# Mamba loop of a fused kernel: dt products with 64 rows each, and scalings, a copy and tap products at other places of the batch step

## The chip, the core and the metric

The kernel runs on one core of a Trainium2 chip. The core has five engines that run their own instruction streams and wait for each other through semaphores: TensorE (PE, matrix products and transposes into PSUM), VectorE (DVE), ScalarE (ACT), GpSimd (POOL) and SyncE (SP, which issues most DMAs). The metric is the device time of one execution in microseconds; the time before is the median of three runs.

## What is computed

The reference is a chain of two blocks: an attention with experts, and then four Mamba layers with a second expert stage. The change touches only the Mamba layers. Their input is one sequence of 512 tokens for each of 4 batches, 128 wide; the inner width is 256, the state has 16 entries per channel. Cut to what matters:

```python
def _mamba_layer(x, in_w, cw, cb, xp_w, dtw, dtb, A_log, D, ow):
    xi, z = jnp.split(jnp.einsum('bld,ed->ble', x, in_w), 2, axis=-1)
    xc = jax.nn.silu(causal_conv4(xi, cw) + cb)
    dt, Bm, Cm = jnp.split(jnp.einsum('bld,ed->ble', xc, xp_w), [DT_RANK, DT_RANK + D_STATE], axis=-1)
    delta = jax.nn.softplus(jnp.einsum('blr,dr->bld', dt, dtw) + dtb)
    # per token t: h = exp(delta_t * A) * h + (delta_t * u_t) * B_t ;  y_t = sum over states of h * C_t, and + u * D
    y = _selective_scan(xc, delta, -jnp.exp(A_log), Bm, Cm, D)
    return jnp.einsum('bld,od->blo', y * jax.nn.silu(z), ow)
```

DT_RANK is 8 and D_STATE is 16. The convolution is folded into the projection: four tap products per half of the channels, each on the input shifted by one token.

## The kernel before

The Mamba loop is one block with a hand-written instruction stream per engine. It runs 16 batch steps, `step(l, b)` for layer l and batch b. A step holds 32 units. A unit is 32 channels times 4 states on the 128 partitions, with 512 tokens along the free axis; `units[p] = (p // 8, p % 8)` gives the group of states k and the group of channels g. For each unit, in turn:

- ScalarE makes the decay, exp(dt x A) (`decay`, L2198), into one of 8 buffers (`DR`); decay p waits until scan p - 8 has been done.
- TensorE turns the scaled inputs of the unit into a PSUM bank by four transposes (`input_of`, L2008). There are three such banks (`dbx`), so the transposes of unit v wait for scan v - 3.
- VectorE runs the scan (`scan`, L2316), which needs both, into one of 8 buffers `hs`.
- GpSimd multiplies two units' results by C (`weigh`, L1885) into `hcm`, and TensorE folds four of them at a time into `y_bank` (`fold_quad`, L2024).

While step b scans its units, the engines also make ready the next batch n = b + 1, and their instructions stand between the units at fixed places. v, w, u and p are the unit on TensorE, ScalarE, VectorE and GpSimd after which a piece stands. In order:

- x's SiLU (`silu_xi`, L2122, two activations of which the first reads `slot[0]`) and z's SiLU (`silu_z`, L2127) at w = 1, with a table load ahead and one behind. Then TensorE projects x to dt, B and C (`x_proj`, L1960, at v = 0), and ScalarE copies that into `dbc` (`copy_dbc`, w = 3).
- `dt_proj` (L1972, L1973, v = 4): two products, one per half of the channels. Rows 0 to 72 of `dbc` hold dt at rows 0 to 7 and again at 64 to 71, with ones at rows 40 and 72 for the bias. The first product reads rows 0 to 63, the second rows 64 to 72. `turn_b` (L1967) turns B, and `copy_bt` (L2143) copies it.
- softplus on ScalarE (`abs_dt`, `exp_dt`, `log_dt`) and VectorE (`make_dt`, `make_du`, u = 9 to 11). du is dt x u; `copy_dt` brings dt to SBUF, from where SyncE spreads it through DRAM.
- TensorE turns du (`turn_du`, L1984, v = 16 and 18), ScalarE copies it (`copy_dut`, L2138), and then du is scaled by B, 16 pieces for each of four groups k. Group 0 is made by VectorE in four instructions (`scale_by_b`, L2307), which read the turned du in PSUM but start after ScalarE's copy. Groups 1 to 3 are shared by ScalarE (L2176) and GpSimd (L1874).
- the tap products for the batch after (`xi`, L1939): four for the half h = 1 and four for h = 0. The first for h = 0 waits until VectorE has done two of its four scalings, as it writes a PSUM bank (`slot[1]`) that these read.
- z's products (`z`, L1952) at v = 29, after the transposes of unit 29: h = 1 into `slot[2]`, then h = 0 into `slot[0]`, for which x's first SiLU must have read that bank.
- the end of the batch before: folds, `gate_y`, `out_proj` (L1996, v = 11, 12, into `slot[2]`, which the copy of B must have read), `copy_out`.

The first of a layer's steps also scales the diagonal of D and copies A's rows on ScalarE (`d_of_layer`, `a_of_layer`).

## Time and profile before

| | us |
|---|---|
| median of three runs | 1363.73 (1362.3 to 1366.82) |
| the profiled execution | 1364.82 |
| its span | 1363.0 |
| first scan of the Mamba loop to the last | 619.49 to 1346.2 |
| one step, scan 0 to scan 0 of the next batch (896.18 to 941.07) | 44.89 |

The profile is of one execution. Times in the trace are counted from the start of its span. A row of the timeline merges instructions of one kind that follow each other: when the first starts, how long until the last ends, what it is, how many, and in brackets the idle time of the engine ahead of it and what ended that. An instruction's duration runs until its result is written, and the next one of the same engine starts some 0.1 us before that, so what an instruction costs in a full stream is the distance from start to start. Each fp32 product or transpose shows as one or two matrix instructions.

### The profile page before, as it was taken

To read this page: it belongs to the slowest core of one execution; us is meant where nothing else is said; L and a number is where in the kernel's file an instruction comes from. 1 tells how busy PE (TensorE), PEld (TensorE's weight loads), DVE (VectorE), ACT (ScalarE), POOL (GpSimd) and SP (SyncE) were. 2 spreads that over 40 slices of the span, in tenths; PEclk is the share of its full clock that TensorE was granted. 3 is DMA by queue.
4 is the path that set the end of the run, shared out by engine and by line. 5 is a ranking of instruction groups with operands and counts; after the bars stand their busy time and mean duration, and the time that the engine had idled before them with its cause. 6 is when DMAs were issued, how large, how long until landed. Compare 5 with 4: busy or idle time off the path is not lost. (4 is left out here: it accounts for less than half of the span.)

```text
span 1363.0 us, 21785 instructions
## 1 busy us (share of the span) xinstructions
PE 1173.0 (86%) x6683; PEld 622.3 (46%) x6683; DVE 1106.9 (81%) x1571; ACT 1041.3 (76%) x1817; POOL 951.3 (70%) x857
## 2 busy tenths in 40 slices
PE   6377599999827999988999999999999999999776
PEld 4362134444414657744444444444445444444432
DVE  6865599999776332227999999999999999999995
ACT  4336599999733223348999999999999999999981
POOL 7661501111174452328999999999999999999995
PEclk9685699999966999998999999999999999999997
DMA  2032223333106402440444244414442444234410
GB/s 69 9 108 76 89 65 103 119 107 115 47 26 236 149 20 82 126 106 24 103 101 109 56 88 105 99 61 93 101 104 57 90 103 108 60 73 101 110 55 16
DMA packets 87846, 118.25 MB, mean 87 GB/s; under 512 B 17805, under 2 KB 49016, under 8 KB 87360
## 3 DMA queue, kind: packets, MB, share of 16 engines
q1 hardware_dynamic: 81472, 99.63, 28.3%
q0 software_dynamic: 6272, 17.38, 4.3%
q8 instruction: 49, 0.80, 0.3%
q14 instruction: 53, 0.43, 0.1%
HBM read 90.84 MB, written 26.92 MB: 86 GB/s over the span
## 5 line engine op out<-in xcount | busy, mean ns | idle before, releaser
L1885 POOL TENSOR_TENSOR hcm<-hs,Cc 128x1024 f32<-128x1024 f32 x256 | 602.7, 2378 | 15.3 <-issue 7.6
L2316 DVE TENSOR_TENSOR_SCAN hs<-decay,dbx 128x512 f32<-128x512 f32 x512 | 589.9, 1202 | 21.6 <-PE dbx L2008 14.0
L2198 ACT ACTIVATE decay<-dtr,a_cur 128x512 f32<-128x512 f32 x512 | 357.1, 720 | 5.1 <-DVE hs L2316 4.7
L2008 PEld LDWEIGHTS dbx<-ident_sb,scaled 128*128 128x128 f32 x2048 | 229.8, 142 | 270.4 <-issue 136.8
L2008 PE MATMUL dbx<-ident_sb,scaled 128*128 128x128 f32 x2048 | 303.4, 281 | 36.4 <-DVE hs L2316 33.6
L2176 ACT ACTIVATE scaled<-duT,BT 128x256 f32<-128x256 f32 x514 | 235.3, 504 | 0.1
L2024 PE MATMUL y_bank<-hcm,fold_sb 128*32 128x512 f32 x1024 | 138.2, 612 | 5.1 <-POOL hcm L1885 5.1
L920 ACT ACTIVATE ex<-tt 128x1024 f32<-128x1024 f32 x128 | 137.3, 1073 | 6.2 <-DVE tt L970 5.0
L1939 PE MATMUL slots<-XT,w_tap 128*128 128x512 f32 (+1 forms) x240 | 122.6, 597 | 20.1 <-DVE scaled L2307 18.9
L1874 POOL TENSOR_SCALAR scaled<-duT,BT 128x256 f32<-128x256 f32 x270 | 127.7, 488 | 14.2 <-ACT duT L2138 14.2
L969 DVE TENSOR_TENSOR tt<-bank_l,gt 128x512 f32<-128x512 f32 x128 | 87.5, 684 | 27.8 <-PE bank_l L813 21.1
L914 ACT ACTIVATE gt<-bank_d,dgh 128x512 f32<-128x512 f32 x128 | 90.1, 704 | 14.9 <-DMA b_mo<-in_b_mo 13.8
L970 DVE SCALAR_TENSOR_TENSOR tt<-bank_l,gt 128x512 f32<-128x512 f32 x128 | 87.1, 681 | 0.0
L853 PE MATMUL bank_pv<-ex,v_head 128*32 128x512 f32 x512 | 73.4, 649 | 9.2 <-issue 8.3
L2307 DVE TENSOR_TENSOR scaled<-slots,BT 128x1024 f32<-128x1024 f32 x60 | 71.9, 1199 | 0.3 <-ACT duT L2138 0.3
L742 POOL CAST weight_rows<-w_row 128x1 uint32 (+1 forms) x24 | 4.4, 185 | 82.6 <-PE bank_e L840 82.4
L1587 DVE TENSOR_TENSOR hid<-sil,u_bank 128x512 f32<-128x512 f32 x32 | 21.9, 687 | 46.0 <-ACT sil L1523 21.7
L1668 DVE TENSOR_TENSOR hid<-sil,u_bank 128x320 f32<-128x320 f32 x32 | 15.6, 488 | 52.0 <-ACT sil L1546 45.2
L736 POOL COPY dgh<-delta_gain_sb 128x1 f32<-128x1 f32 (+1 forms) x8 | 1.4, 182 | 75.5 <-PE bank_pv L853 54.1
L1415 POOL DMA_INDIRECT shares_of_tokens<-eo,to_u x18 | 17.2, 954 | 47.0 <-ACT eo L1567 43.4
L1523 ACT ACTIVATE sil<-g_bank 128x512 f32<-128x512 f32 x32 | 19.1, 597 | 39.5 <-PE u_bank L1441 32.6
L1939 PEld LDWEIGHTS slots<-XT,w_tap 128*128 128x128 f32 x240 | 36.7, 191 | 26.6 <-issue 26.6
(345 smaller groups left out, 1918.0 us busy)
## 6 DMA issues: line engine op xcount, KB each, us to landing
dtr<-dt_turn SPq DMA_DIRECT2D x60, 512.0 KB, 8.6
Cc<-bc_turn SPq DMA_DIRECT2D x256, 64.0 KB, 2.1
dt_turn<-dt SPq DMA_DIRECT2D x15, 512.0 KB, 2.8
conv_row<-in_conv_row SPq DMA_DIRECT2D x4, 512.0 KB, 6.1
shares_of_tokens<-zeros SPq DMA_DIRECT2D x2, 1024.0 KB, 9.8
w_rg<-in_w_rg SPq DMA_DIRECT2D x8, 256.0 KB
w_ru<-in_w_ru SPq DMA_DIRECT2D x8, 256.0 KB
w_rd<-in_w_rd SPq DMA_DIRECT2D x8, 256.0 KB
```

The source lines that it names most:

```text
L914: nc.scalar.activation(gt[:, st % RING, :], bank_d[st % 2][:, :], ACT.Tanh, scale=dgh[:, i:i + 1]).then_inc(s_G, 1)
L920: nc.scalar.activation(ex[:, (st // 4) % 2, st % 4, :, :], tt[:, st % RING, :, :], ACT.Exp).then_inc(s_E, 1)
L969: nc.vector.tensor_tensor(tt[:, st % RING, 0, :], bank_l[st % 2][:, 0, :], gt[:, st % RING, :], ALU.add)
L970: nc.vector.scalar_tensor_tensor(tt[:, st % RING, 1, :], bank_l[st % 2][:, 1, :], -1.0, gt[:, st % RING, :], ALU.mult, ALU.subtract).then_ ...
L1874: nc.gpsimd.tensor_scalar(scaled[:, buffer_of(l, n, k), kk, :, j, :], duT[:, n % 2, kk, :].rearrange("p (g c) -> p g c", c=32), BT[:, n % ...
L1885: nc.gpsimd.tensor_tensor(hcm[:, r - 1:r + 1, :], hs[:, p % HR - 1:p % HR + 1, :], Cc[:, k:k + 1, :].broadcast_to([P, 2, 512]), ALU.mult). ...
L1939: last = mm(dst[h][:, d:512], w_tap[:, 3 - d, P * h:P * h + P], XT[:, n % 4, 0:512 - d], start=(d == 0), stop=(d == 3))
L2008: last = nc.tensor.transpose(dbx[bank_of[p]][:, P * kk:P * kk + P], scaled[:, buffer_of(l, b, k), kk, g, :, :].rearrange("p j c -> p (j c) ...
L2024: last = mm(y_bank[h][32 * q:32 * q + 32, :], fold[:, :], hcm[:, ring_of(l, b, p + q), :], start=False, stop=(k == 3), tile_position=(0, 3 ...
L2176: nc.scalar.activation(scaled[:, buffer_of(l, n, k), kk, :, j, :], duT[:, n % 2, kk, :].rearrange("p (g c) -> p g c", c=32), ACT.Copy, sca ...
L2198: nc.scalar.activation(dec[:, p % DR, :], dtr[:, b % 2, g, :], ACT.Exp, scale=a_cur[:, 4 * g + k:4 * g + k + 1]).then_inc(s_dec, 1)
L2316: nc.vector.tensor_tensor_scan(hs[:, p % HR, :], dec[:, p % DR, :], dbx[bank_of[p]][:, :], 0.0, ALU.mult, ALU.add).then_inc(s_sc, 1)
```

## The change

- `dbc` and `w_dt` get 128 rows instead of 73, and VectorE clears rows 64 to 127 of `dbc` once, ahead of the loop. The second dt product reads 64 rows (64 to 127) instead of 9.
- ScalarE: two scalings (group 1, pieces 12 and 13) stand between x's SiLU and z's at w = 1 instead of at w = 2. The softplus parts stand one unit earlier (w = 7, 8, 9), `copy_bt` at w = 10 instead of 7, and `copy_dut` at w = 19 instead of 21.
- Two scalings (group 2, pieces 6 and 7) go from GpSimd at p = 5 to ScalarE at w = 8.
- VectorE's four scalings stand after scans 17, 19, 21, 23 instead of 20, 22, 24, 26.
- TensorE: the last tap product for h = 1 stands at v = 21 instead of 22, those for h = 0 at 23 to 26 instead of 24 to 27.

```diff
-            w_dt = sb(st5, "w_dt", [73, 256])
+            w_dt = sb(st5, "w_dt", [P, 256])
...
-            dbc = sb(st5, "dbc", [73, 512])
+            dbc = sb(st5, "dbc", [P, 512])
...
-                    own_scales = {1: (2, (2, 3)), 3: (2, (4, 5)), 5: (2, (6, 7))}
+                    own_scales = {1: (2, (2, 3)), 3: (2, (4, 5))}
...
-                        mm(slot[1][:, :], w_dt[64:73, P:2 * P], dbc[64:73, :], start=True, stop=True, tile_position=(64, 0)).then_inc(s_dtp, 1)
+                        mm(slot[1][:, :], w_dt[64:P, P:2 * P], dbc[64:P, :], start=True, stop=True, tile_position=(64, 0)).then_inc(s_dtp, 1)
...
                             if more(l, n + 1):
-                                if v in (17, 19, 20, 22):
-                                    xi(l, n + 1, 1, ((17, 19, 20, 22).index(v),))
-                                if v in (24, 25, 26, 27):
-                                    xi(l, n + 1, 0, ((24, 25, 26, 27).index(v),))
+                                if v in (17, 19, 20, 21):
+                                    xi(l, n + 1, 1, ((17, 19, 20, 21).index(v),))
+                                if v in (23, 24, 25, 26):
+                                    xi(l, n + 1, 0, (v - 23,))
...
-                        nc.scalar.activation(dbc[:, :], slot[2][0:73, :], ACT.Identity, bias=one_row[:, 0:1]).then_inc(s_dbc, 1)
+                        nc.scalar.activation(dbc[0:73, :], slot[2][0:73, :], ACT.Identity, bias=one_row[:, 0:1]).then_inc(s_dbc, 1)
...
                             if w == 1 and not first(l, b):
                                 if more(l, n):
                                     silu_xi(l, n)
+                                for x in (12, 13):
+                                    scale_by_b(l, b, 1, x)
                                 silu_z(l, b)
                                 act.preload_act_table_set("natural_log_exp_and_others")
...
-                                if w == (9 if first(l, b) else 7):
+                                early = 0 if first(l, b) else 1
+                                if w == 8 - early:
+                                    abs_dt(l, n)
+                                if w == 9 + early:
                                     copy_bt(l, n)
-                                if w == 8:
-                                    abs_dt(l, n)
-                                if w == 9:
+                                if w == 9 - early:
                                     exp_dt(l, n)
-                                if w == 10:
+                                if w == 10 - early:
                                     log_dt(l, n)
                                 if w == 15:
                                     copy_dt(l, n)
-                                if w == 21:
+                                if w == 19:
                                     copy_dut(l, n)
...
-                            if w in (2, 4) and not first(l, b):
-                                for x in (w + 10, w + 11):
+                            if w == 4 and not first(l, b):
+                                for x in (14, 15):
                                     scale_by_b(l, b, 1, x)
+                            if w == 8 and not first(l, b):
+                                for x in (6, 7):
+                                    scale_by_b(l, b, 2, x)
...
+                    nc.vector.memset(dbc[64:P, :], 0.0)
                     TT(one_row[:, :], ident[0:73, 40:41], ident[0:73, 72:73], ALU.add).then_inc(s_gz, 1)
...
-                            if u in (20, 22, 24, 26) and more(l, n):
-                                scale_by_b(l, n, (u - 20) // 2)
+                            if u in (17, 19, 21, 23) and more(l, n):
+                                scale_by_b(l, n, (u - 17) // 2)
```

VectorE, from the last product for du (after scan 11) to the scans at the step's end, before. The x13 at the end are scans 27 to 31 and the next step's 0 to 7:

```order
L2287 TENSOR_TENSOR du<-slots,xc 128x512
L2316 SCALAR_TENSOR_TENSOR hs<-decay,dbx 128x512 x9
L2307 TENSOR_TENSOR scaled<-slots,BT 128x1024
L2316 SCALAR_TENSOR_TENSOR hs<-decay,dbx 128x512 x2
L2307 TENSOR_TENSOR scaled<-slots,BT 128x1024
L2316 SCALAR_TENSOR_TENSOR hs<-decay,dbx 128x512 x2
L2307 TENSOR_TENSOR scaled<-slots,BT 128x1024
L2316 SCALAR_TENSOR_TENSOR hs<-decay,dbx 128x512 x2
L2307 TENSOR_TENSOR scaled<-slots,BT 128x1024
L2316 SCALAR_TENSOR_TENSOR hs<-decay,dbx 128x512 x13
```

The same place of VectorE in the changed kernel:

```order
L2294 TENSOR_TENSOR du<-slots,xc 128x512
L2323 SCALAR_TENSOR_TENSOR hs<-decay,dbx 128x512 x6
L2314 TENSOR_TENSOR scaled<-slots,BT 128x1024
L2323 SCALAR_TENSOR_TENSOR hs<-decay,dbx 128x512 x2
L2314 TENSOR_TENSOR scaled<-slots,BT 128x1024
L2323 SCALAR_TENSOR_TENSOR hs<-decay,dbx 128x512 x2
L2314 TENSOR_TENSOR scaled<-slots,BT 128x1024
L2323 SCALAR_TENSOR_TENSOR hs<-decay,dbx 128x512 x2
L2314 TENSOR_TENSOR scaled<-slots,BT 128x1024
L2323 SCALAR_TENSOR_TENSOR hs<-decay,dbx 128x512 x16
```

The four scalings have moved up past three scans, from after scan 20 to after scan 17.

ScalarE, from the copy of the layer's output (`XT`, at w = 16) to the copy of du, before. `scaled` are pieces of groups 2 and 3:

```order
L2168 ACTIVATE XT<-slots 128x512
L2176 ACTIVATE scaled<-duT,BT 128x8x32 x2
L2198 ACTIVATE decay<-dtr,a_cur 128x512
L2176 ACTIVATE scaled<-duT,BT 128x8x32 x2
L2198 ACTIVATE decay<-dtr,a_cur 128x512 x2
L2176 ACTIVATE scaled<-duT,BT 128x8x32 x2
L2198 ACTIVATE decay<-dtr,a_cur 128x512
L2176 ACTIVATE scaled<-duT,BT 128x8x32 x2
L2198 ACTIVATE decay<-dtr,a_cur 128x512
L2138 ACTIVATE duT<-slots 128x1024
```

The same place of ScalarE in the changed kernel:

```order
L2168 ACTIVATE XT<-slots 128x512
L2176 ACTIVATE scaled<-duT,BT 128x8x32 x2
L2198 ACTIVATE decay<-dtr,a_cur 128x512
L2176 ACTIVATE scaled<-duT,BT 128x8x32 x2
L2198 ACTIVATE decay<-dtr,a_cur 128x512 x2
L2138 ACTIVATE duT<-slots 128x1024
```

Four scalings and two decays that stood ahead of the copy of du now stand behind it.

TensorE, the last tap products, the transposes of the units around them (x4 is one unit) and z's products (L1952), before:

```order
L1939 MATMUL slots<-XT,w_tap 128x510
L2008 MATMUL dbx<-ident_sb,scaled 128x128 x4
L1939 MATMUL slots<-XT,w_tap 128x509
L2008 MATMUL dbx<-ident_sb,scaled 128x128 x8
L1952 MATMUL slots<-XT,w_in 128x512 x2
L2008 MATMUL dbx<-ident_sb,scaled 128x128 x4
```

The same place of TensorE in the changed kernel:

```order
L1939 MATMUL slots<-XT,w_tap 128x510
L2024 MATMUL y_bank<-hcm,fold_sb 32x512 x4
L2008 MATMUL dbx<-ident_sb,scaled 128x128 x4
L1939 MATMUL slots<-XT,w_tap 128x509
L2008 MATMUL dbx<-ident_sb,scaled 128x128 x12
L1952 MATMUL slots<-XT,w_in 128x512 x2
L2008 MATMUL dbx<-ident_sb,scaled 128x128 x4
```

The last tap product has moved ahead of one more unit's transposes; z's products stay behind those of unit 29.

## Rows read from the trace of the kernel before

**Rows 1.** Stretches: us, busy us of PE, PEld, DVE, ACT, POOL, then PEclk, DMA, GB/s

```profile
896.18:941.07 44.89, 42.22 (x254) 21.61 (x253) 44.11 (x44) 43.26 (x78) 44.68 (x33) 1.00 0.44 97
986.05:1030.95 44.90, 42.23 (x254) 21.63 (x253) 44.10 (x43) 43.94 (x81) 44.62 (x33) 1.00 0.38 87
```

**Rows 2.** Timeline of VectorE: start, us, engine line operation tiles count [idle before]

```profile
899.19 7.18 DVE L2316 TENSOR_TENSOR_SCAN hs<-decay,dbx 128x512 f32<-128x512 f32 x6 [0.36 <-PE dbx L2008]
...
914.30 10.10 DVE L2316 TENSOR_TENSOR_SCAN hs<-decay,dbx 128x512 f32<-128x512 f32 x9
924.32 1.20 DVE L2307 TENSOR_TENSOR scaled<-slots,BT 128x1024 f32<-128x1024 f32 x1
...
932.14 2.32 DVE L2316 TENSOR_TENSOR_SCAN hs<-decay,dbx 128x512 f32<-128x512 f32 x2
...
935.50 6.76 DVE L2316 TENSOR_TENSOR_SCAN hs<-decay,dbx 128x512 f32<-128x512 f32 x6
942.49 1.22 DVE L2316 TENSOR_TENSOR_SCAN hs<-decay,dbx 128x512 f32<-128x512 f32 x1 [0.23 <-ACT decay L2198]
944.07 5.90 DVE L2316 TENSOR_TENSOR_SCAN hs<-decay,dbx 128x512 f32<-128x512 f32 x5 [0.36 <-PE dbx L2008]
```

**Rows 3.** Timeline of TensorE in the same step

```profile
916.77 0.63 PE L2008 MATMUL dbx<-ident_sb,scaled 128*128 128x128 f32 x4 [0.55 <-DVE hs L2316]
917.24 0.60 PE L1984 MATMUL slots<-ident_sb,du 128*128 128x128 f32 x4
...
919.58 0.60 PE L1984 MATMUL slots<-ident_sb,du 128*128 128x128 f32 x4
...
929.02 1.10 PE L1939 MATMUL slots<-XT,w_tap 128*128 128x512 f32 x2 [1.35 <-DVE scaled L2307]
...
935.85 1.94 PE L1952 MATMUL slots<-XT,w_in 128*128 128x512 f32 x4
...
940.08 1.88 PE L1960 MATMUL slots<-xc,w_xp 128*73 128x512 f32 x4
941.80 0.60 PE L2008 MATMUL dbx<-ident_sb,scaled 128*128 128x128 f32 x4
...
944.78 1.12 PE L1972 MATMUL slots<-dbc,w_dt 64*128 64x512 f32 x2
945.84 1.12 PE L1973 MATMUL slots<-dbc,w_dt 9*128 9x512 f32 x2
```

**Rows 4.** Waits from 664 to 1346 us: total, times, longest

```profile
PE slots L1939 <- DVE scaled L2307: 17.6, 13, 1.4
...
ACT BT L2143 <- PE slots L1967: 7.5, 11, 0.7
```

**Rows 5.** Timeline of TensorE in the attention stage

```profile
261.16 0.39 PE L812 MATMUL bank_l<-XT 48*128 48x512 bf16 x1
261.17 0.39 PE L813 MATMUL bank_l<-XT 48*128 48x512 bf16 x1
```

**Rows 6.** Timeline of ScalarE: the first step, then the step of rows 2

```profile
653.34 1.02 ACT L2138 ACTIVATE duT<-slots 128x1024 f32<-128x1024 f32 x1
...
922.84 1.02 ACT L2138 ACTIVATE duT<-slots 128x1024 f32<-128x1024 f32 x1
...
933.07 1.34 ACT L2198 ACTIVATE decay<-dtr,a_cur 128x512 f32<-128x512 f32 x2
...
935.73 1.27 ACT L2122 ACTIVATE xc<-slots,pre_cols 128x512 f32<-128x512 f32 x2
937.89 1.02 ACT L2127 ACTIVATE zs<-slots 128x1024 f32<-128x1024 f32 x1 [0.89 <-PE slots L1952]
...
942.26 0.67 ACT L2133 ACTIVATE dbc<-slots,one_row 73x512 f32<-73x512 f32 x1
```

**Rows 7.** Timeline of VectorE, the first step's first scaling

```profile
654.49 1.23 DVE L2307 TENSOR_TENSOR scaled<-slots,BT 128x1024 f32<-128x1024 f32 x1 [0.32 <-ACT duT L2138]
```

**Rows 8.** Instructions by line, 664 to 1346 us: busy us, mean ns, idle before

```profile
L2176 ACT ACTIVATE scaled<-duT,BT 128x256 f32<-128x256 f32 x476 | 218.3, 504 | 0.0
```

## Prediction

> **What bounds the kernel now.** I read the page first; its busy shares are over the whole span, which holds other stages, so they say little here. The Mamba loop is 16 batch steps in a row, so I read one step by itself, from scan 0 of one batch to scan 0 of the next: 44.89 us, with VectorE 44.11, GpSimd 44.68, ScalarE 43.26 and TensorE 42.22 busy [rows 1]. All four are nearly full, so what matters is where VectorE, on which the others depend in turn, loses its last microsecond.
>
> VectorE: nine scans in a row go from 914.30 to 924.32, so a scan takes 1.113 us, start to start; the four scalings and six scans from 924.32 to 935.50 take 11.18, 1.118 each [rows 2]. It idles in two places that have a row of their own, 0.23 us ahead of scan 1 and 0.36 ahead of scan 2, and the six scans from scan 2 on take 7.18 us where six need 5 x 1.113 + 1.20 = 6.77 [rows 2]. The first wait is put down to a decay of ScalarE, but TensorE's four transposes for unit 1 start at 941.80 and take 0.60, so they end at 942.40, 0.09 ahead of scan 1 at 942.49 [rows 2, 3]: it is TensorE that is late. In this step it was held up at 929.02, where a tap product waited 1.35 us for VectorE's second scaling; none of its rows from there to the next step's dt products shows a wait [rows 3]. The list of waits has that hold-up 13 times, 17.6 us [rows 4]. So the circle runs: scaling, taps, z products, transposes, scans, scaling. I cut the step at four points of VectorE: scan 2 (899.19), scan 12 (914.30), first scaling (924.32), scan 26 (932.14 + 1.12 = 933.26) and the next scan 2 (944.07). The pieces are 15.11 + 10.02 + 8.94 + 10.81 = 44.88 [rows 2].
>
> **The change, part by part.** *dt products.* They take 1.06 us each, one after the other (944.78, 945.84) [rows 3]. The row nearest to two products at rows 0 and 64 is the attention's pair of 48 rows each, which start at 261.16 and 261.17 [rows 5]. I take the same here, so 1.06 us of TensorE goes. It is worth most of the 0.41 us lost after scan 2, as transposes 5 to 7 come earlier: I take 0.39, between 0 and 0.41, so that scan 2 to scan 12 needs 15.11 - 0.39 = 14.72. The Trainium skill bears on this. 
>
> *du's copy and the scalings.* VectorE's first scaling now comes after six scans from scan 12 instead of nine, at scan 12 + 6 x 1.113 = 6.68. It waits for ScalarE's copy of du, and that for TensorE's second turn of du. That turn can't come earlier than today: the transposes of unit 16 wait 0.55 us for VectorE (three dbx banks, so unit v waits for scan v - 3), and the turn, two units on, ends at 919.58 + 0.60 = 920.18, 5.88 after scan 12 [rows 2, 3]. I add 0.04 to reach ScalarE (an estimate, under the 0.09 from transposes to scan above), the copy's 1.02, and 0.13 from copy to scaling, as in the first step, where the copy of 653.34 ends at 654.36 and the scaling starts at 654.49 [rows 6, 7]. That is scan 12 + 7.07: VectorE waits 0.39, where today the copy ends at 923.86, 0.46 ahead of the scaling [rows 2, 6]. The bounds are 0 and 0.5; I take 0.39, since its long links are rows. Moving the copy from unit 21 to 19 takes four scalings and two decays from ahead of it, 4 x 0.40 + 2 x 0.61 = 2.82 us, so ScalarE comes to it just in time (below).
>
> *After the first scaling.* Until scan 26 there are now four scalings and eight scans: 11.18 + 2 x 1.113 = 13.41. Today scan 26 comes ahead of the fourth scaling; now all four lie ahead of it.
>
> *Taps and the batch's end.* The 1.35 wait goes, since transposes 23 wait for scan 20, which ends after the second scaling. But TensorE doesn't keep that lead. Transposes 29, just ahead of z, wait for scan 26: its end (+1.20), about 0.1, and 0.47 for the transposes (916.77 to 917.24), so z can start at scan 26 + 1.77 [rows 3]. Today it starts at 935.85, scan 26 + 2.59. TensorE gains 0.82 against scan 26, while VectorE's work from scan 26 to scan 2 loses one scaling, 1.118. From z to scan 2 TensorE's work is the same, 944.07 - 935.85 = 8.22 [rows 2, 3]. That gives scan 26 + 9.99, against 8 x 1.113 = 8.90 of work: 1.09 us lost, where today it is 10.81 - 8.90 - 1.12 = 0.79.
>
> *ScalarE's order.* Two scalings now fill the 0.89 wait ahead of z's SiLU [rows 6], and B's copy moves from unit 7 to 10, out of a wait of up to 0.7 us [rows 4]. Two more scalings come from GpSimd, some 0.40 us each start to start (0.504 with the tail [rows 8]); ScalarE has 44.89 - 43.26 = 1.63 idle [rows 1], which covers them. But it can't run as far ahead as it would. Decay 1 of the next batch waits for scan 25 (eight decay buffers), which now ends at scan 26 + 0.09. From decay 1 (the second of 933.07, so 933.68) to the end of x's first SiLU (935.73 + 0.69 = 936.42) are 2.74 [rows 6]. The second z product writes the bank that this SiLU reads, so with 0.04 and 0.05 for the two hand-overs it starts at scan 26 + 2.92, and not at 1.77 + 0.86 = 2.63 (0.86 is half of x's projection, 940.08 to 941.80 [rows 3]). From the second z product (936.71) to scan 2 are 7.36. So scan 26 to scan 2 is 10.28, or 9.99 without this wait; I take 10.28.
>
> *GpSimd* loses two scalings. It is only 0.2 idle [rows 1], but none of VectorE's waits above is for it, so this is worth 0, and if it were the bound at most the two scalings, about 1 us a step. The clearing of dbc is one instruction of VectorE ahead of the loop: 0 to 1 us in all, taken as 0.
>
> **The sum.** A step becomes 14.72 + 7.07 + 13.41 + 10.28 = 45.48, against 44.88: 0.60 longer. ScalarE's own way comes to the same. The copy of dbc waits for x's projection, which ends at 941.96, 5.25 after the second z product; from the copy of dbc (942.26, a step earlier 897.38) to du's copy (922.84) are 25.46, less B's wait with its restart 0.77, less 2.82, plus 0.80 for GpSimd's two: 22.67 [rows 3, 6]. Scan 26 + 2.92 + 5.25 + 22.67 = 30.84; TensorE's way to du's copy is 10.28 + 14.72 + 5.92 = 30.92. In the first batch of a layer ScalarE does 0.68 us more (43.94 against 43.26) [rows 1], and is the later one by 0.6. Fourteen steps x 0.60 = 8.4, three layer starts x 0.6 = 1.8, less about 0.3 in the last steps, which have no taps: 9.9 us. The profiled execution took 1364.82 (span 1363.0 and 1.8 around it), 1.1 above the median of the runs shown, 1363.73. So 1364.8 + 9.9 = 1374.7, and on the median's footing 1373.6; I say 1373.
>
> **The rivals.** *A, the lead lasts (faster).* If TensorE reached z 1.1 us or more earlier against scan 26, the 0.79 and the 0.41 lost today would both go, and ScalarE would be the bound at 43.26 + 0.80 = 44.06: 14 x 0.82 = 11.5 us less, 1352. For it: the 1.35 wait, the longest of the step on TensorE, does go. Against: the 0.55 at unit 16 shows that three banks hold TensorE to VectorE's pace. *B, neither new wait arises (no change).* With du's copy in time and z not held by x's SiLU a step is 14.72 + 6.68 + 13.41 + 9.99 = 44.80: 14 x 0.08 = 1.1 less, 1363. For it: both waits are a few tenths, at the end of long chains. *C, the dt products stay one after the other.* 15.11 stands for 14.72: 14 x 0.39 = 5.5 more, 1379. For it: they are fp32 and run in two passes each, and the pair of 48 rows is bf16. *D, only du's copy holds.* 1373 - 14 x 0.29 = 1369.
>
> **How the numbers follow.** The forecast has 45% at 1373, D 15% at 1369, C 12% at 1379, B 14% at 1363, A 14% at 1352. A change of 0.3%, about 4 us, is what a measurement here can tell from none; so slower (above 1367.8) is forecast, C and D: 0.72. Same is B, 0.14; faster is A, 0.14. The range holds all but A and a little at the top: 1361 to 1379.
>
> **What would show it.** Right: a step of 45.3 to 45.7; a wait of about 0.4 us for du's copy ahead of the first scaling in each step; no 1.35 wait ahead of a tap, and waits for scans at transposes 23 to 29 in its place; 0.9 to 1.4 us lost by VectorE from scan 31 to scan 2, and none at scans 5 to 7; dt products that start within 0.1 us of each other. Wrong: z that starts earlier than scan 26 + 1.7, or a copy of du that ends ahead of the scan before the first scaling.

## The result, and the profile after

The changed kernel takes 1376.27 us in the median (1372.43 to 1381.76), the kernel before beside it 1365.37 (1360.46 to 1367.54). The ratio is 1.0089, with a 95% interval from 1.0069 to 1.0108: slower by 10.9 us between the medians, where the forecast had 9.9. The profiled execution took 1375.29, with a span of 1373.2.

Lines of the changed kernel: the scan is L2323, VectorE's scaling L2314; those of TensorE and the activations named below are as before. First the stretches of a normal step (scan 0 to scan 0) and of the first step of a layer, which answer to [rows 1]; columns as there:

```profile
897.70:943.34 45.64, 42.15 (x254) 21.02 (x253) 44.21 (x43) 44.23 (x80) 43.76 (x31) 1.00 0.43 96
988.99:1035.45 46.46, 42.23 (x254) 21.02 (x253) 44.22 (x43) 45.02 (x83) 43.55 (x31) 1.00 0.37 84
```

Each engine is idle for 1.4 us or more, ScalarE (busy for 44.23 of 45.64) the least, and VectorE's idle time has grown from 0.78 to 1.43. So the step is set by waits. VectorE's timeline in the same step, to hold against [rows 2]:

```profile
900.73 6.78 DVE L2323 TENSOR_TENSOR_SCAN hs<-decay,dbx 128x512 f32<-128x512 f32 x6 [0.36 <-PE dbx L2008]
...
915.44 6.77 DVE L2323 TENSOR_TENSOR_SCAN hs<-decay,dbx 128x512 f32<-128x512 f32 x6
922.57 1.22 DVE L2314 TENSOR_TENSOR scaled<-slots,BT 128x1024 f32<-128x1024 f32 x1 [0.37 <-ACT duT L2138]
...
932.66 1.20 DVE L2314 TENSOR_TENSOR scaled<-slots,BT 128x1024 f32<-128x1024 f32 x1
933.78 8.07 DVE L2323 TENSOR_TENSOR_SCAN hs<-decay,dbx 128x512 f32<-128x512 f32 x7
942.21 2.33 DVE L2323 TENSOR_TENSOR_SCAN hs<-decay,dbx 128x512 f32<-128x512 f32 x2 [0.36 <-PE dbx L2008]
944.80 1.22 DVE L2323 TENSOR_TENSOR_SCAN hs<-decay,dbx 128x512 f32<-128x512 f32 x1 [0.26 <-issue]
946.38 3.44 DVE L2323 TENSOR_TENSOR_SCAN hs<-decay,dbx 128x512 f32<-128x512 f32 x3 [0.36 <-PE dbx L2008]
```

Six scans from scan 2 on take 6.78 and not 7.18: what was lost at scans 5 to 7 is gone. In its place stand 0.37 ahead of the first scaling, and three waits, 0.98 in all, at scans 31, 1 and 2 around the batch's end, where the kernel before had two, 0.59, at scans 1 and 2 [rows 2]. The row of 933.78 begins with scan 24, so scan 26 starts at 933.78 + 2 x 1.113 = 936.01.

TensorE in the same step, which answers to [rows 3]:

```profile
920.72 0.60 PE L1984 MATMUL slots<-ident_sb,du 128*128 128x128 f32 x4
...
928.33 0.66 PE L2008 MATMUL dbx<-ident_sb,scaled 128*128 128x128 f32 x4 [0.41 <-DVE hs L2323]
...
931.69 0.66 PE L2008 MATMUL dbx<-ident_sb,scaled 128*128 128x128 f32 x4 [0.54 <-DVE hs L2323]
...
937.26 0.66 PE L2008 MATMUL dbx<-ident_sb,scaled 128*128 128x128 f32 x4 [0.46 <-DVE hs L2323]
937.75 1.02 PE L1952 MATMUL slots<-XT,w_in 128*128 128x512 f32 x2
939.00 1.10 PE L1952 MATMUL slots<-XT,w_in 128*128 128x512 f32 x2 [0.22 <-ACT xc L2122]
...
947.09 0.69 PE L1972 MATMUL slots<-dbc,w_dt 64*128 64x512 f32 x1
947.10 0.69 PE L1973 MATMUL slots<-dbc,w_dt 64*128 64x512 f32 x1
```

The wait of 1.35 us ahead of a tap has gone, and three waits of transposes for scans have come, at units 23, 25 and 29. The dt products start 0.01 us apart, where they were 1.06 apart. ScalarE, which answers to [rows 6]:

```profile
921.42 1.03 ACT L2138 ACTIVATE duT<-slots 128x1024 f32<-128x1024 f32 x1
...
936.13 0.72 ACT L2198 ACTIVATE decay<-dtr,a_cur 128x512 f32<-128x512 f32 x1 [0.33 <-DVE hs L2323]
...
938.17 1.26 ACT L2122 ACTIVATE xc<-slots,pre_cols 128x512 f32<-128x512 f32 x2
...
940.19 1.02 ACT L2127 ACTIVATE zs<-slots 128x1024 f32<-128x1024 f32 x1
```

The list of waits of the loop has them as follows (total, times, longest), where [rows 4] had 17.6 us for the taps:

```profile
DVE scaled L2314 <- ACT duT L2138: 7.5, 14, 1.2
...
PE slots L1952 <- ACT xc L2122: 3.2, 14, 0.3
```

Decay 1 (936.13) waits for a scan, x's SiLU stands behind it, and TensorE's second z product behind the first activation of that; z's SiLU no longer waits. Where the time went, from steps 1 to 13 of both traces (first scan of step 1 to that of step 14): 584.1 us before, 595.9 after, so 11.8 more. The first step and the last but one are 0.6 and 0.7 shorter, the last one 2.4 longer (more on that below): from the first scan to the last the loop is 12.8 longer. What lies ahead of it and behind it was 2.2 and 0.5 shorter in these two executions, which leaves 10.2 in the span.

### The profile page after: what moved, and what is told of

It reads as the page before. It is cut to its first block and busy times, and to the rows that moved or that the text cites. A ratio compares the mean times of both kernels' runs of the same rounds, so it can differ in the third digit from the quotient of the medians.

```text
span 1373.2 us, 21786 instructions
## 1 busy us (share of the span) xinstructions
PE 1162.7 (85%) x6683; PEld 609.8 (44%) x6683; DVE 1112.3 (81%) x1572; ACT 1056.3 (77%) x1847; POOL 938.7 (68%) x827
## 5 line engine op out<-in xcount | busy, mean ns | idle before, releaser
L1885 POOL TENSOR_TENSOR hcm<-hs,Cc 128x1024 f32<-128x1024 f32 x256 | 603.3, 2381 | 43.8 <-DVE hs L2323 21.6
L2323 DVE TENSOR_TENSOR_SCAN hs<-decay,dbx 128x512 f32<-128x512 f32 x512 | 589.4, 1202 | 21.9 <-PE dbx L2008 16.2
L2008 PE MATMUL dbx<-ident_sb,scaled 128*128 128x128 f32 x2048 | 315.6, 283 | 69.3 <-DVE hs L2323 65.4
L2176 ACT ACTIVATE scaled<-duT,BT 128x256 f32<-128x256 f32 x544 | 247.2, 500 | 0.1
L1874 POOL TENSOR_SCALAR scaled<-duT,BT 128x256 f32<-128x256 f32 x240 | 114.9, 497 | 13.2 <-ACT duT L2138 13.2
L2314 DVE TENSOR_TENSOR scaled<-slots,BT 128x1024 f32<-128x1024 f32 x60 | 72.3, 1206 | 8.3 <-ACT duT L2138 8.3
L1407 POOL DMA_INDIRECT expert_rows<-XR,rows_u x32 | 31.3, 979 | 18.9 <-PE o_bank L1448 9.4
```

Of the source, the lines that this page charges most:

```text
L1874: nc.gpsimd.tensor_scalar(scaled[:, buffer_of(l, n, k), kk, :, j, :], duT[:, n % 2, kk, :].rearrange("p (g c) -> p g c", c=32), BT[:, n % ...
L1885: nc.gpsimd.tensor_tensor(hcm[:, r - 1:r + 1, :], hs[:, p % HR - 1:p % HR + 1, :], Cc[:, k:k + 1, :].broadcast_to([P, 2, 512]), ALU.mult). ...
L2008: last = nc.tensor.transpose(dbx[bank_of[p]][:, P * kk:P * kk + P], scaled[:, buffer_of(l, b, k), kk, g, :, :].rearrange("p j c -> p (j c) ...
L2176: nc.scalar.activation(scaled[:, buffer_of(l, n, k), kk, :, j, :], duT[:, n % 2, kk, :].rearrange("p (g c) -> p g c", c=32), ACT.Copy, sca ...
L2323: nc.vector.tensor_tensor_scan(hs[:, p % HR, :], dec[:, p % DR, :], dbx[bank_of[p]][:, :], 0.0, ALU.mult, ALU.add).then_inc(s_sc, 1)
```

## Experiments

The pieces of a step are cut as in the prediction, at VectorE's scan 2, scan 12, first scaling, scan 26 and next scan 2; "step" runs from scan 0 to the next scan 0, so it can differ from the sum of the pieces by a few hundredths. They are taken from one profile of each kernel and repeat from one normal step to the next within 0.03, but for the last piece, which is longer in some steps of most kernels (by 0.3, seldom by 1 to 2). "Layer" is the first step of the third layer, "last" the step without a successor, from its scan 0 to the end of its scan 31. Ratios are to the kernel before as run beside each, with their 95% intervals.

| kernel | 2-12 | 12-scaling | scaling-26 | 26-2 | step | layer | last | median | ratio |
|---|---|---|---|---|---|---|---|---|---|
| before | 15.11 | 10.02 | 8.95 | 10.81 | 44.88 | 44.91 | 45.99 | 1365.37 | 1 |
| changed | 14.71 | 7.13 | 13.44 | 10.37 | 45.64 | 46.46 | 48.35 | 1376.27 | 1.0089 (1.0069-1.0108) |
| a: dt products alone | 14.71 | 10.01 | 8.95 | 10.81 | 44.51 | 44.76 | 45.93 | 1361.66 | 0.9961 (0.9938-0.9983) |
| b: dt products undone | 15.11 | 7.13 | 13.44 | 10.36 | 46.05 | 46.44 | 48.31 | 1381.75 | 1.0141 (1.0091-1.0191) |
| c: moves undone | 14.71 | 10.02 | 8.95 | 10.91 | 44.59 | 46.82 | 46.40 | 1368.09 | 1.0017 (0.9998-1.0036) |
| d: scalings one scan later | 14.71 | 7.79 | 12.30 | 10.37 | 45.17 | 45.41 | 45.74 | 1372.34 | 1.0052 (1.0034-1.0070) |
| e: copy of du at unit 21 | 14.71 | 9.94 | 13.44 | 10.37 | 48.45 | 49.28 | 48.36 | 1419.11 (one run) | |
| f: SiLUs at unit 0 | 14.71 | 7.13 | 13.44 | 9.91 | 45.19 | 45.99 | 47.10 | 1370.53 | 1.0040 (1.0018-1.0061) |
| g: fourth scaling at 26 | 14.71 | 7.79 | 11.17 | 10.93 | 44.60 | 45.41 | 48.74 | 1363.05 | 0.9988 (0.9968-1.0008) |
| h: g, and fold at unit 3 | 14.68 | 7.79 | 11.17 | 10.93 | 44.57 | 45.40 | 48.42 | 1362.67 | 0.9979 (0.9959-0.9998) |
| i: two scalings back on GpSimd | 14.71 | 7.13 | 13.44 | 10.36 | 45.64 | 45.66 | 49.35 | 1377.0 | 1.0075 (1.0049-1.0101) |
| j: h, and SiLUs at unit 0 | 14.68 | 7.79 | 11.17 | 10.36 | 44.03 | 44.78 | 48.41 | 1353.41 | 0.9912 (0.9892-0.9932) |
| k: j, one scaling back | 14.68 | 7.79 | 11.17 | 10.36 | 44.03 | 44.37 | 49.24 | 1354.04 | 0.9918 (0.9892-0.9944) |
| l: j, and sums from PSUM | 14.68 | 7.79 | 11.17 | 10.36 | 44.03 | 44.79 | 41.53 | 1344.85 | 0.9850 (0.9821-0.9879) |

**a. The dt products alone**, in the kernel before (with 128 rows for `dbc` and `w_dt`, and the one clearing).

```diff
-                        mm(slot[1][:, :], w_dt[64:73, P:2 * P], dbc[64:73, :], start=True, stop=True, tile_position=(64, 0)).then_inc(s_dtp, 1)
+                        mm(slot[1][:, :], w_dt[64:P, P:2 * P], dbc[64:P, :], start=True, stop=True, tile_position=(64, 0)).then_inc(s_dtp, 1)
```

> The kernel before, with nothing changed but the dt products (64 rows each, dbc and w_dt of 128 rows, the one clearing). Theory: the two products start within 0.1 us of each other and take 1.06 us off TensorE, scan 2 to scan 12 goes from 15.11 to about 14.72, and the step from 44.89 to 44.5, or to 44.6 if GpSimd's 16 products of 2.34 us and 16 scalings of 0.45 end up as the bound; that is 4 to 6 us less in all. Rival (the saving lies beside other work and is lost elsewhere): a step of 44.9 and no difference.

The first piece falls to 14.71, the others stay, and the kernel is 0.4% faster: 3.3 us between the medians, a little under the 4 to 6 expected. So the part of the change that helps is worth 0.4 us a step in the kernel before as well. Its step, as a stretch:

```profile
853.04:897.55 44.51, 41.36 (x254) 21.31 (x253) 43.89 (x44) 43.27 (x78) 44.51 (x33) 1.00 0.37 85
```

GpSimd is busy for all of the 44.51, which points to it as the next bound.

**b. The dt products undone**, in the changed kernel.

```diff
-                        mm(slot[1][:, :], w_dt[64:P, P:2 * P], dbc[64:P, :], start=True, stop=True, tile_position=(64, 0)).then_inc(s_dtp, 1)
+                        mm(slot[1][:, :], w_dt[64:73, P:2 * P], dbc[64:73, :], start=True, stop=True, tile_position=(64, 0)).then_inc(s_dtp, 1)
```

> The changed kernel, with the second dt product on 9 rows again. Theory: the products are 1.06 us apart again, scan 2 to scan 12 goes from 14.71 back to 15.1, the other three pieces of the step stay, so the step goes from 45.65 to 46.0 and the time is about 6 us above the changed kernel's, 17 above the kernel before. Rival (with the other waits present the dt products are not on the path any more): a step of 45.65 and no difference from the changed kernel.

```profile
950.54 1.12 PE L1972 MATMUL slots<-dbc,w_dt 64*128 64x512 f32 x2
951.59 1.12 PE L1973 MATMUL slots<-dbc,w_dt 9*128 9x512 f32 x2
```

The products are one after the other again (TensorE's timeline, above), 0.40 comes back in the first piece and nowhere else. With a, the term of the dt products is settled from both sides.

**c. The moves undone**: VectorE's scalings, du's copy and the taps at their old places, the rest as changed.

```diff
-                            if u in (17, 19, 21, 23) and more(l, n):
+                            if u in (20, 22, 24, 26) and more(l, n):
...
-                                if w == 19:
+                                if w == 21:
                                     copy_dut(l, n)
...
-                                if v in (17, 19, 20, 21):
+                                if v in (17, 19, 20, 22):
...
-                                if v in (23, 24, 25, 26):
+                                if v in (24, 25, 26, 27):
```

> The changed kernel, with VectorE's scalings back after scans 20, 22, 24 and 26, du's copy back at unit 21 and the tap products back at their old units; the dt products, ScalarE's order, and the two scalings taken from GpSimd stay changed. Theory (the moved scalings and their waits make the step longer): the pieces are 14.7, 10.0, 8.9 and 10.8, so a step of 44.4 to 44.6, 4 to 7 us less than the kernel before. Rival (ScalarE's new order and its two more scalings make it longer): a step of 45.3 or more, as in the changed kernel, and slower than before.

In the normal step the theory holds: 44.59. So ScalarE's order and its two more scalings cost a normal step 0.08 against a; the moves cost it 1.05. But the time, 3.1 above the kernel before, missed the 4 to 7 below it that were expected. The first steps of a layer take longer: 46.82 in two of them, 2.06 more than in a, and 45.41 in the other. VectorE's timeline in one of the two:

```profile
1015.66 1.23 DVE L2314 TENSOR_TENSOR scaled<-slots,BT 128x1024 f32<-128x1024 f32 x1 [0.66 <-ACT duT L2138]
...
1026.08 1.22 DVE L2323 TENSOR_TENSOR_SCAN hs<-decay,dbx 128x512 f32<-128x512 f32 x1 [1.36 <-ACT decay L2198]
```

There ScalarE is behind, once with du's copy and once with a decay. The rival (ScalarE's order and its two more scalings) had a part of the truth, in 3 steps of 16.

**d. VectorE's scalings one scan later**, after 18, 20, 22 and 24.

```diff
-                            if u in (17, 19, 21, 23) and more(l, n):
+                            if u in (18, 20, 22, 24) and more(l, n):
```

> The changed kernel, with VectorE's four scalings one scan later, after scans 18, 20, 22 and 24. Theory: du's copy ends ahead of the scan before the first scaling, so the wait of 0.37 us there goes; the pieces are 14.71, 7 x 1.113 = 7.80, 13.44 - 1.113 = 12.33 and 10.37, so a step of 45.2, 0.4 below the changed kernel's 45.65 and 0.3 above the kernel before: 4 to 5 us slower than before. Rival (the wait only moves, since ScalarE's chain to du's copy is the longest circle): a wait of about 0.4 stays and the step is 45.6.

```profile
917.90 1.20 DVE L2314 TENSOR_TENSOR scaled<-slots,BT 128x1024 f32<-128x1024 f32 x1
```

The first scaling follows the scans without a wait (VectorE's timeline), and the step is 45.17, as worked out. The wait doesn't move with the scaling. The loop of the profiled execution is 3.3 longer than before; the medians differ by more, 7.4, where 4 to 5 were expected. The normal step doesn't account for that. The profiled execution was the fastest of the ten (1364.97), so what made the others longer isn't shown.

**e. du's copy at unit 21 again**, the scalings as changed: the suspected wait made larger.

```diff
-                                if w == 19:
+                                if w == 21:
                                     copy_dut(l, n)
```

> The changed kernel, with du's copy on ScalarE back at unit 21; VectorE's scalings stay after scans 17, 19, 21 and 23. So four scalings and two decays (2.82 us) come ahead of the copy again. Theory (the chain to du's copy is a circle that holds the step): the wait ahead of the first scaling grows from 0.37 by 2.5 to 2.9 us in each step and the step goes from 45.65 to 48.1 to 48.5; some 40 us more in all. Rival (the copy's wait is a side effect, the step is set by the batch's end): the wait grows, but the time lost there comes back at the end of the batch, where 0.6 to 1.4 us are lost today, and the step is 46.5 to 47.5.

```profile
943.20 1.22 DVE L2314 TENSOR_TENSOR scaled<-slots,BT 128x1024 f32<-128x1024 f32 x1 [3.17 <-ACT duT L2138]
```

The wait grows by 2.80, four scalings and two decays of ScalarE, and the step by 2.81. Nothing of it comes back at the batch's end. The copy of du is on the circle that holds the step.

**f. Both SiLUs at unit 0**, so that x's no longer stands behind decay 1.

```diff
-                            if w == 1 and not first(l, b):
+                            if w == 0 and not first(l, b):
```

> The changed kernel, with x's and z's SiLU and what stands between them at unit 0 instead of unit 1 on ScalarE, so that x's SiLU no longer stands behind decay 1, which waits for scan 25. Theory (x's SiLU holds the second z product by 0.2 to 0.3 us): scan 26 to the next scan 2 goes from 10.37 to 10.1, and the step from 45.65 to 45.35 to 45.45. Rival (z's products are set by scan 26 and TensorE alone): 10.37 and 45.65 stay; or decay 1, now behind both SiLUs and a table load, is late for scan 1, and the step is longer than 45.65.

```profile
935.81 1.88 PE L1952 MATMUL slots<-XT,w_in 128*128 128x512 f32 x4
```

TensorE's four z instructions now run in one row without a wait, and the last piece falls from 10.37 to 9.91. That is 0.46, more than my 0.2 to 0.3: the second product started 1.25 behind the first and not 0.86 (0.39), and the transposes behind it came 0.93 later and not 0.86 (0.07).

**g. The fourth scaling behind scan 26**, as in the kernel before; the others after 18, 20 and 22.

```diff
-                            if u in (17, 19, 21, 23) and more(l, n):
+                            if u in (18, 20, 22, 26) and more(l, n):
```

> The changed kernel, with VectorE's scalings after scans 18, 20, 22 and 26. Theory (what counts is how many scalings lie between scan 26 and z's products: z waits for scan 26 plus 1.77 anyway, so the fourth scaling is free behind scan 26, and lengthens the step ahead of it): the pieces are 14.71, 7.80, 11.15 and 10.7 (the fourth scaling ends 2.41 after scan 26, z starts 0.04 later, and 8.22 after that comes scan 2), so a step of 44.3 to 44.4: 0.5 below the kernel before, 6 to 8 us less in all. Rival (the place of the fourth scaling doesn't matter, only du's copy and x's SiLU do): 45.2, as with scalings after 18, 20, 22 and 24.

The step is 0.57 shorter than in d, so the place of the fourth scaling counts: ahead of scan 26 it costs 1.13 (12.30 against 11.17), behind it 0.56 (10.93 against 10.37), since half of it falls into time in which VectorE would be waiting. But the step came to 44.60 and not 44.3: the last piece was 10.93, not 10.7. The time can't be told from that of the kernel before, where 6 to 8 us less were expected: the last step is 2.8 longer, and two of a layer's first steps 0.5.

**h. The first fold of the batch before at unit 3** instead of 1, on top of g.

```diff
-                                if v == 1:
+                                if v == 3:
                                     fold_quad(l, b - 1, 3, 0)
```

> As with VectorE's scalings after scans 18, 20, 22 and 26, and the first fold of the batch before moved on TensorE from unit 1 to unit 3, so that about 1 us of TensorE's work between z's products and the transposes of unit 2 goes. Theory (the chain scalings, z, transposes, scan 2 is the last one that holds the step): scan 26 to the next scan 2 goes from 10.7 to at least 10.02, where VectorE is full, and ScalarE with 43.26 + 0.80 = 44.06 of work binds: a step of 44.0 to 44.1, some 11 us below the kernel before. Rival (the fold's time comes back behind unit 3, at scans 5 to 7): a step of 44.3 to 44.5 with new idle time at those scans.

Both theory and rival missed: the step stays at 44.57, and no idle time came up at scans 5 to 7. The normal step as a stretch:

```profile
891.88:936.47 44.59, 41.63 (x254) 21.16 (x253) 43.97 (x43) 44.01 (x80) 43.71 (x31) 1.00 0.44 98
```

ScalarE's 44.01 and one wait of 0.52 ahead of the copy of dbc (ScalarE's timeline; here from g, where it is the same) fill the step of 44.59:

```profile
889.15 1.03 ACT L2127 ACTIVATE zs<-slots 128x1024 f32<-128x1024 f32 x1
...
893.34 0.68 ACT L2133 ACTIVATE dbc<-slots,one_row 73x512 f32<-73x512 f32 x1 [0.52 <-PE slots L1960]
```

z's SiLU frees the bank into which x is projected, and the copy of dbc needs that projection. In between ScalarE has a table load and two decays, 0.52 too little. That is the new theory, which j tests; c, with 44.59 and the same wait of 0.52, fits it too.

**i. The two scalings back on GpSimd**, the rest as changed.

```diff
-                    own_scales = {1: (2, (2, 3)), 3: (2, (4, 5))}
+                    own_scales = {1: (2, (2, 3)), 3: (2, (4, 5)), 5: (2, (6, 7))}
...
-                            if w == 8 and not first(l, b):
-                                for x in (6, 7):
-                                    scale_by_b(l, b, 2, x)
```

> The changed kernel, with the two scalings that ScalarE took over (group 2, pieces 6 and 7) back on GpSimd. Theory (in a normal step TensorE's way sets du's copy, in the first step of a layer ScalarE's): the normal step stays at 45.65 with its wait of 0.37 us for the copy; in the three first steps of a layer the copy comes 0.8 us earlier, so their wait falls from 1.17 to about 0.4 and they take 45.65 instead of 46.45; 2.4 us less than the changed kernel in all. Rival (ScalarE's two scalings are the cause of the longer step): the wait of 0.37 goes in every step and the step is 45.2 or less. Second rival: GpSimd, with 0.9 us more of work a step, becomes the bound, and the step is over 45.65.

```profile
1017.92 1.23 DVE L2311 TENSOR_TENSOR scaled<-slots,BT 128x1024 f32<-128x1024 f32 x1 [0.38 <-ACT duT L2138]
```

The normal step doesn't move: ScalarE now has 0.31 of idle time ahead of the copy of du, and the copy starts 0.10 behind the end of TensorE's turn of du, as in the changed kernel. In the first steps of a layer, one of which the row is from, the wait is 0.38 where the changed kernel has 1.17, and they take 45.66. So a normal step's copy of du waits for TensorE, and that of a layer's first step for ScalarE, by just the two scalings. The 2.4 us that were expected from this don't show in the time (9.8 above the kernel before, for 10.9): the last step is 1.0 longer.

**j. h with both SiLUs at unit 0.** Three decays now lie between z's SiLU and the copy of dbc.

```diff
-                            if w == 1 and not first(l, b):
+                            if w == 0 and not first(l, b):
```

> VectorE's scalings after scans 18, 20, 22 and 26, the first fold of the batch before at unit 3, and both SiLUs at unit 0 on ScalarE. With the fold alone moved the step stayed at 44.59: ScalarE has 44.0 us of work in it and one wait of 0.52, ahead of the copy of dbc, with two decays between z's SiLU and that copy. Theory (this turn of ScalarE, z's SiLU, x's projection, dbc's copy, is what holds the step there): with three decays there the wait goes, and the step is ScalarE's work, 44.0 to 44.1; 0.5 x 13, some 7 us, below the time with the fold alone moved, and 9 to 11 below the kernel before. Rival (another chain holds the step): 44.5 or more, with ScalarE idle elsewhere.

```profile
841.04:885.07 44.03, 41.41 (x254) 21.21 (x253) 43.77 (x44) 43.96 (x80) 43.27 (x31) 1.00 0.36 86
```

The wait ahead of the copy of dbc is gone in the trace, and the step is 44.03, with ScalarE busy for 43.96 of it. This version is 0.9% below the kernel before.

**k. j with one of the two scalings back on GpSimd.**

```diff
-                    own_scales = {1: (2, (2, 3)), 3: (2, (4, 5))}
+                    own_scales = {1: (2, (2, 3)), 3: (2, (4, 5)), 5: (2, (7,))}
...
-                                for x in (6, 7):
+                                for x in (6,):
                                     scale_by_b(l, b, 2, x)
```

> The same as with the fold at unit 3 and both SiLUs at unit 0, and one of the two scalings (group 2, piece 7) back on GpSimd. Theory: if ScalarE's work is the bound, it falls by 0.40 to 43.6, and GpSimd with 43.6 + 0.45 = 44.05 is next, so the step is 44.05: no difference that can be measured from the version with both on ScalarE, and 0.4 us less in each first step of a layer. Rival (VectorE's 43.7 is what is left): 43.7, some 4 us less.

```profile
933.53:977.56 44.03, 41.42 (x254) 21.25 (x253) 43.77 (x44) 43.80 (x80) 43.94 (x32) 1.00 0.38 89
```

Now GpSimd is busy for 43.94, and the step is the same. VectorE's 43.77 is 0.3 behind them: this loop has three engines at their end.

**l. j with the last step's sums read from PSUM.** The last stage multiplies the turned output by the gate and adds it to the residual; the product now stays in PSUM, and TensorE's later turns of an output wait for the sum and not only for the product, so that they don't overwrite it.

```diff
-                            pe.wait_ge(s_r6, 2 * b - 3)
+                            pe.wait_ge(s_r6, 2 * b - 2)
...
-                        TT(GATE[:, tl, :], slot[turn_slot[b]].rearrange("p (t d) -> p t d", d=D), GATE[:, tl, :], ALU.mult).then_inc(s_r6, 1)
+                        turned = slot[turn_slot[b]].rearrange("p (t d) -> p t d", d=D)
+                        TT(turned, turned, GATE[:, tl, :], ALU.mult).then_inc(s_r6, 1)
...
-                        TT(x_last[:, tl, :], x_last[:, tl, :], GATE[:, tl, :], ALU.add).then_inc(s_r6, 1)
+                        TT(x_last[:, tl, :], x_last[:, tl, :], turned, ALU.add).then_inc(s_r6, 1)
```

> The version with scalings after scans 18, 20, 22 and 26, the fold at unit 3 and both SiLUs at unit 0, and the last stage's three sums inside the last step read their second operand from PSUM and not from SBUF (the gated product stays in PSUM). In that version these three sums of VectorE, 128x512 each, take 7.32, 1.43 and 0.81 us; the first starts 0.22 us behind the first of three products that GpSimd has in a row and ends 0.56 behind the last. Theory (a VectorE instruction that reads two operands from SBUF can't run beside a product of GpSimd, which reads SBUF too, and comes to its turn only where GpSimd pauses): with one operand in PSUM each takes 0.7 to 0.8, and the last step goes from 48.4 to 41 to 44 us, so 4 to 7 us less in all. Rival (the sums are long for another reason, their writing or the wait for their data): they stay at 1.4 to 7 us, and so does the time.

```profile
1300.31 0.69 DVE L2348 TENSOR_TENSOR dtr<-dtr,slots 128x512 f32<-128x512 f32 x1
...
1307.20 0.69 DVE L2348 TENSOR_TENSOR dtr<-dtr,slots 128x512 f32<-128x512 f32 x1
```

GpSimd's timeline beside them:

```profile
1300.10 14.04 POOL L1885 TENSOR_TENSOR hcm<-hs,Cc 128x1024 f32<-128x1024 f32 x6
```

Each sum takes 0.69, though GpSimd is busy with products throughout, and the last step takes 41.53 instead of 48.41. This is the fastest version: 1.5% below the kernel before.

## Why the prediction came out as it did

- **dt products.** 15.11 to 14.72 was forecast, 14.71 measured, and a and b show that it is this edit alone. Rival C (they stay one after the other) is out. Of the two rules of the Trainium skill, the trace agrees with that of "TensorEngine Tiling (Array Packing)" (Key Properties): 9 rows behind 64 are 1.05 us apart, 64 behind 64 are 0.01 apart.
- **du's copy.** 7.07 and a wait of 0.39 were forecast; 7.13 and 0.37 came. The 0.06 is the hand-over from the turn to the copy: 0.04 was estimated, and 921.42 - (920.72 + 0.60) = 0.10 measured. d removes the wait, e makes it larger, i shows that in a normal step the copy is held by TensorE's turn of du.
- **After the first scaling.** 13.41 forecast, 13.44 measured.
- **The batch's end.** z at scan 26 + 1.77 was forecast and came at 937.75 - 936.01 = 1.74. TensorE's lead is spent in the three waits for scans, so rival A (the lead lasts) is out, and with both new waits there, so is B (neither arises). The hold of the second z product by x's SiLU is there, which rules out D, but **it was mis-sized**: 0.29 in the forecast (2.92 against 2.63), 0.46 by f. The piece was 10.37 for 10.28, and without the hold 9.91 for 9.99. VectorE loses 10.37 - 8.90 = 1.47 in it, just outside the 0.9 to 1.4 that was named as a sign.
- **ScalarE.** In normal steps it is just in time, as forecast. In the first steps of a layer it is later by 0.80 and not 0.6, and i shows that the two scalings are the whole of this. The term "three layer starts x 0.6" was too small.
- **GpSimd.** Its relief was put at 0, and i confirms it for the changed kernel: with 0.9 us more of work for GpSimd the step is 45.64.
- **The sum.** A step became 0.76 longer and not 0.60: 0.16 under, with 0.09 in the last piece, 0.06 ahead of the first scaling and 0.03 behind it. Steps 1 to 13 then gave 11.8 where the forecast's own terms give 9.6 (13 x 0.60 + 1.8).
- **The first step of the loop.** It is the fourteenth of the forecast's 14 x 0.60, and that step failed: it became 0.6 shorter (51.28 for 51.91). Its piece from scan 2 to scan 12 fell by 1.67, from 22.33 to 20.66; a has 20.64 there and b 22.36, so the dt products are worth more in this step. (c, g and l have the pair too and 21.6 to 21.7 there; why isn't shown.)
- **The last steps.** "Less about 0.3" failed. The last step but one gave 0.7, but the last one took 48.35 and not 45.99, for a reason that the forecast had no term for (the last section).
- **The number.** The loop became 12.8 longer and not 9.9. That the medians differ by only 10.9, so near the forecast, is in part luck: in the profiled executions the stages around the loop, in which nothing is changed but for the one clearing, were 2.7 shorter.

So direction and mechanism of the normal step were right, one wait and one class of steps were sized too small, the first step went the other way, and the end of the loop was not seen.

## What to carry to other kernels

In this loop, moving TensorE's taps earlier gained nothing by itself, since its transposes are paced by a ring of three buffers: TensorE's lead of 1.35 us was spent in waits for scans within six units. What counts is which work lies between the event that paces the end of the batch and the next batch's first results; one scaling moved from ahead of scan 26 to behind it is worth 0.57 us a step. Cut a step at a few fixed events and write the pieces into a table: they add up, they show which edit changed which piece, and a step that stays the same through several edits (44.57 to 44.60 in c, g and h) points at an engine's own chain.

## What was not expected of the hardware

The last step holds three sums of VectorE of 128x512 with both operands in SBUF. The fourth, behind the loop, where GpSimd has no product left, takes 0.69. In the changed kernel, VectorE's timeline and then GpSimd's:

```profile
1322.65 7.38 DVE L2347 TENSOR_TENSOR dtr<-dtr,GATE 128x512 f32<-128x512 f32 x1
...
1336.22 1.44 DVE L2347 TENSOR_TENSOR dtr<-dtr,GATE 128x512 f32<-128x512 f32 x1
...
1354.96 0.79 DVE L2347 TENSOR_TENSOR dtr<-dtr,GATE 128x512 f32<-128x512 f32 x1
...
1369.78 0.69 DVE L2347 TENSOR_TENSOR dtr<-dtr,GATE 128x512 f32<-128x512 f32 x1
```

```profile
1322.46 7.02 POOL L1885 TENSOR_TENSOR hcm<-hs,Cc 128x1024 f32<-128x1024 f32 x3
...
1338.93 19.02 POOL L1885 TENSOR_TENSOR hcm<-hs,Cc 128x1024 f32<-128x1024 f32 x8 [1.82 <-DVE hs L2323]
```

The first sum begins 0.19 behind the first of three products and ends at 1330.03, 0.55 behind the last (1329.48). The third stands beside eight products in a row and takes only 0.79: it ends 0.55 behind the seventh, and the eighth takes 2.80 instead of 2.37. In the kernel before, the three sums took 6.30 in all and not 9.61:

```profile
1314.38 0.94 DVE L2340 TENSOR_TENSOR dtr<-dtr,GATE 128x512 f32<-128x512 f32 x1
...
1321.51 4.47 DVE L2340 TENSOR_TENSOR dtr<-dtr,GATE 128x512 f32<-128x512 f32 x1
...
1344.24 0.89 DVE L2340 TENSOR_TENSOR dtr<-dtr,GATE 128x512 f32<-128x512 f32 x1
```

```profile
1316.09 9.35 POOL L1885 TENSOR_TENSOR hcm<-hs,Cc 128x1024 f32<-128x1024 f32 x4
```

The second of them ends at 1325.98, 0.54 behind GpSimd's four products (1325.44). In every trace but that of l, each of the three sums ends 0.54 to 0.55 behind the end of an instruction of GpSimd, and l, which takes one operand out of SBUF, shows that this is what makes them long. The Trainium skill, "SBUF — State Buffer" (Who interferes with whom), has a VectorE instruction with two SBUF inputs contend with a GpSimd instruction that reads SBUF, and calls the pair of ports that the two share an exclusive lock. The trace agrees: either the sum waits, or, as at the eighth product, GpSimd does. When a sum gets its turn isn't shown: the first sum of the changed kernel was passed over at the end of two products, the third got in behind the first product that ended. VectorE's other products of this size here, which read PSUM and at most one operand from SBUF, took 0.66 to 0.69.

This is where the 2.4 us come from that the forecast missed in the last step: its sums are 3.3 longer, and the rest of it is 0.9 shorter. Over all kernels of the table the last step without its three sums is 38.7 to 39.7 us, while the sums alone come to between 2.1 (l) and 10.6 (i).
